# Dummy transposes and a reordered ScalarE queue at the opening of a feed-forward stage

**Profiler page.** The page is one execution under the profiler, slowest core; times in us unless marked ns, Lnnn a source line. Parts: engine busy times, 40 slices in busy tenths (PEclk is TensorE's granted clock), DMA queues, the critical chain, the costliest instruction groups (busy, mean ns, idle before and its releaser), DMA issues.

```text
span 255.9 us, 4942 instructions
## 1 busy us (share of the span) xinstructions
PE 237.8 (93%) x1539; PEld 163.5 (64%) x1539; DVE 184.0 (72%) x539; ACT 140.8 (55%) x263; POOL 82.1 (32%) x98
## 2 busy tenths in 40 slices
PE   5958999999999758899999999999999999999993
PEld 5857999999998736355465565564654654655541
DVE  1669889999977688477777787778778778756122
ACT  2321255777667336437648647657656666665640
POOL 8114577677625233033033033023123113210000
PEclk9999999999999996779999999999999999999999
DMA  7993226300000000000000000000000000000001
GB/s 150 240 197 127 82 85 215 158 4 0 3 0 3 0 1 4 0 0 21 3 22 21 0 21 21 0 21 21 6 15 21 19 1 21 21 0 21 22 15 29
DMA packets 18959, 10.25 MB, mean 40 GB/s; under 512 B 11950, under 2 KB 17710, under 8 KB 18816
## 3 DMA queue, kind: packets, MB, share of 16 engines
q1 hardware_dynamic: 16704, 8.88, 13.8%
q10 hardware_dynamic: 2112, 1.05, 2.0%
q0 software_dynamic: 128, 0.13, 0.2%
HBM read 5.86 MB, written 4.19 MB: 39 GB/s over the span
## 4 chain that ended last, share of the span: by engine, by line
PE 84%; DVE 6%; DMA 4%; issue 2%; ACT 2%; POOL 1%; ACTq 1%; DVEq 0%
PE ps L1028 24%; PE ps L1020 14%; PE ps L1021 12%; PE ps L892 8%; DMA x_sb<-in_x_dram 4%; PE ps L942 3%; PE ps L994 3%; PE ps L1040 3%; PE ps L956 3%; PE ps L888 2%; PE ps L873 2%; PE ps L1034 2%; PE ps L882 1%; PE ps L930 1%; PE ps L987 1%
## 5 line engine op out<-in xcount | busy, mean ns | idle before, releaser
L503 ACT ACTIVATE pt<-ps 128x1024 f32<-128x1024 f32 x64 | 64.4, 1024 | 52.9 <-PE ps L1021 52.0
L1028 PE MATMUL ps<-pt,w_sb 128*64 128x512 f32 x256 | 63.0, 615 | 0.0
L1020 PE MATMUL ps<-xhl,w_hh 128*128 128x512 f32 x124 | 54.2, 437 | 0.3 <-ACT pt L503 0.3
L1021 PE MATMUL ps<-xm,w_aug 82*128 82x512 f32 x124 | 51.2, 413 | 0.0
L366 POOL TENSOR_TENSOR rstd<-var,minus_half 128x4 f32<-128x4 f32 x16 | 16.1, 1007 | 105.4 <-DVE var L736 105.4
L1020 PEld LDWEIGHTS ps<-xhl,w_hh 128*128 128x128 f32 x124 | 24.2, 195 | 18.2 <-ACT pt L503 11.8
L1028 PEld LDWEIGHTS ps<-pt,w_sb 128*64 128x64 f32 x256 | 16.0, 140 | 29.7 <-issue 24.2
L1021 PEld LDWEIGHTS ps<-xm,w_aug 82*128 82x128 f32 x124 | 24.5, 198 | 4.9
L892 PE MATMUL ps<-w_bd,x_pt 128*128 128x128 f32 x192 | 25.3, 275 | 0.0
L892 PEld LDWEIGHTS ps<-w_bd,x_pt 128*128 128x128 f32 x192 | 24.6, 192 | 0.7
L743 DVE TENSOR_TENSOR xhl<-ps,xhl 64x256 fp32r<-64x256 f32 x32 | 13.5, 423 | 14.1 <-ACT xhl L488 13.5
(11 more groups left out here) (117 smaller groups left out, 397.1 us busy)
## 6 DMA issues: line engine op xcount, KB each, us to landing
residual_by_patch<-h_sb SPq DMA_DIRECT2D x8, 256.0 KB, 2.0
h<-residual_by_patch SPq DMA_DIRECT2D x1, 2048.0 KB, 7.8
out_dram<-xc SPq DMA_DIRECT2D x16, 128.0 KB, 2.0
x_sb<-in_x_dram ACTq DMA_DIRECT2D x4, 256.0 KB, 7.2
x_sb<-in_x_dram SPq DMA_DIRECT2D x4, 256.0 KB, 8.1
w_raw<-in_L_ffn_W_dram SPq DMA_DIRECT2D x2, 256.0 KB
posb<-in_L_tok_pos_embed_dram SPq DMA_DIRECT2D x1, 256.0 KB, 10.1
aug_raw<-in_L_ffn_W_dram SPq DMA_DIRECT2D x1, 256.0 KB
```

Source lines behind the costliest of these rows:

```text
L503: nc.scalar.activation(hid[:, pair], ps[:, at:at + 2, :], ACT.Gelu).then_inc(hid_ready, 1)
L1020: nc.tensor.matmul(ps[:, bank, :], w1_hh[:, e, :], xhl[p][:], start=True, stop=False)
L1021: mm = nc.tensor.matmul(ps[:, bank, :], w_aug[:, e * HID:(e + 1) * HID], xm[p][:], start=False, stop=True)
L1028: mm = nc.tensor.matmul(ps[k * E:(k + 1) * E, B_DOWN, :], w2_sb[:, 2 * pair + k, :], hid[:, pair, k, :], start=False, stop=(pair == 3), sk ...
```

**Timings so far.**

| what | value |
|---|---|
| time, median of 3 | 255.49 us (254.63 to 256.6) |
| profiled execution: own time, span | 257.65 us, 255.9 us |
| TensorE busy | 237.8 us, 93% |
| VectorE busy | 184.0 us, 72% |
| ScalarE busy | 140.8 us, 55% |
| GpSimd busy | 82.1 us, 32% |
| mean granted TensorE clock | 0.979 |
| share of the ending chain | TensorE 84%, VectorE 6%, DMA 4%, ScalarE 2% |

**Task.**

```python
h = h + ffn(layernorm(h), ...)

def ffn(x, Wg, bg, W1, b1, W2, b2):        # 8192 tokens, D=64, E=8 experts, H=128
    gate_scores = x @ Wg + bg
    _, idx = top_k(gate_scores, 2)
    mask = one_hot(idx, 8).sum(axis=-2)
    h = gelu(einsum('td,edh->teh', xf, W1) + b1, approximate=False)
    y = einsum('teh,ehd->ted', h, W2) + b2
    out = einsum('ted,te->td', y, mask)
```

**Patch.** In TensorE's queue, 17 instead of 3 fillers stand ahead of the first mask transpose; 6 new ones stand behind it and 8 behind the second. In ScalarE's queue, the copy that makes group 2's high parts (`tokens_high(2, 0)`) stands ahead of group 0's last gelu instead of behind it, and waits for TensorE's fourth up pair first. Every matmul, mask and result stays as it was.

```diff
@@ ScalarE
             squares(2, 0)
-            for pair in range(4):
+            for pair in range(3):
                 gelu(0, pair, False)
+            act.wait_ge(up_ps, 4)
             tokens_high(2, 0)
+            gelu(0, 3, False)
             mask_copy(1, 1)
             squares(3, 1)
@@ TensorE
             transpose2(1, 1)
             up_tokens(0, 0)
             up_tokens(0, 1)
-            keep_clock(3, B_YT)
+            keep_clock(17, B_YT)
             transpose_mask(0, 0)
+            keep_clock(6, B_YT)
             pe.wait_ge(xmx_ready, 1)
             pe.wait_ge(xmm_ready, 1)
             pe.wait_ge(xmm_first, 2)
@@ TensorE
             down(0, 0)
             down(0, 1)
             transpose_mask(1, 1)
+            keep_clock(8, B_YT)
             with pe.Fori(0, 6) as i:
                 group(2 * i + 1, 1)
```

**Effect.** Faster: a run takes 0.85% less time than it did.

| | before | after |
|---|---|---|
| time, median of 11 runs | 255.45 us (254.63 to 257.0) | 253.74 us (251.98 to 254.53) |
| ratio, 95% interval | | 0.9915 [0.9885, 0.9944] |
| profiled execution: own time, span | 257.65 us, 255.9 us | 254.04 us, 252.2 us |
| mean granted clock of it | 0.979 | 0.993 |

The kernel became 1.7 us faster. The two profiled executions differ by more: 3.7 us of span. The ratios in this text leave out executions over 1.5% above a kernel's fastest; medians and means are of all runs.

What follows compares the result with a forecast made beforehand. TensorE was taken to bound the feed-forward part, through its own work and clock. Gains of 3.1 + 1.4 less 0.1 for fillers made 4.4 us, so 251.1 us; predicted 251.2 us, range 250.0 to 254.8 us.

Steps and rivals of the forecast that it cites:

- 3.1 us from the third pair up to the second mask: Opening, third pair's up matmuls at 98.70 to second mask transpose at 106.1: at 2.4 GHz ends near 103.0, gaining 3.1 us.
- 1.4 us in group 1: Group 1, gate to third pair: 5.35 us against about 3.9 us for the same work in group 2, gaining 1.4 us.
- all the new fillers cost 0.1 us together: Opening gaps: fourteen more fillers move the first mask transpose 0.1 us at most, six and eight fit; together about 0.1 us.
- The step that failed most: Whole kernel: the 4.4 us summed from the opening and group 1 was taken off, giving 251.1 us.
- each fall follows a gap and that the change fills the gaps: Around the opening: two stretches at clock 0.5 follow mask gaps of 1.48 and 0.80 us, then 1.27 us; fillers fill these.
- The two terms of the forecast: 3.1 us from the third pair's up matmuls to the second mask transpose, and 1.4 us in group 1.
- ScalarE's new order no effect: ScalarE's queue: gives nothing, since the tokens' high parts come before the mask decides either way.
- The way in which the change could have lost time: Opening: clock falls anyway, fillers take 0.23 us each, eight 1.8 us where 1.3 were idle: 256.1 us; slower by over 1%: 0.04.

**Why the direction and the range held and the gain was 1.7 instead of 4.4 us.**

**The main cause: low clock taken off the ending chain.** In the profiled execution of before TensorE ran at 1.2 GHz from 98.4 to 105.2 us and from 108.6 to 112.1 us, both times in work that sets the end. In the profiled execution after the change it ran these matmuls at 2.4 GHz: eight records of down matmuls took 1.87 instead of 2.82 us, and from the first mask transpose to group 2's gate it took 8.90 instead of 11.94 us. The fillers do this. With all the new fillers and ScalarE's old order the kernel took 253.86 us at a mean clock of 0.991, with the new order and no added filler 255.24 us at 0.981, against 255.44 us at 0.981 before.

**The forecast had 3.1 us from the third pair up to the second mask, and 1.4 us in group 1: right for the execution they were read from.** They measured 3.0 and 1.5 us.

**The forecast let all the new fillers cost 0.1 us together: mis-sized, 0.9 us in the profiled execution.** The 17 fillers ahead of the first mask transpose were laid out for a gap at full clock. In the profiled execution of the changed kernel the clock was down from 91.7 to 95.1 us, in code that was not changed, so the matmuls ahead of the fillers ended late. The mask was complete at 95.70 us and transposed at 96.69. With 15 instead of 5 fillers in the earlier gap at 90 us the clock stayed up in the profiled execution and the same 17 held the mask up by 0.06 us; with ten of them behind a fall at 92 us it was 0.63 us. In before such a fall is nearly free: with three fillers a mask complete at 95.57 us was transposed at 95.63. The other two sets, of six and eight, cost nothing that the profile shows: from the second mask transpose to the gate behind it took 1.60 us without and with the eight.

**The step that failed most: the loss of one execution was taken for that of the median.** The forecast subtracted 4.4 us from 255.5 us, but the 4.4 us were read from an execution of 257.65 us, which is 2.2 us slower. A third profile of the unchanged kernel had its falls at 92.4 and 99.2 us, only the second of them on the ending chain, and a span of 252.0 instead of 255.9 us. Of these 3.9 us the opening made 3.0; the other 0.9 us came later at full clock, where a group took 9.32 instead of 9.40 us, and the cause of that is not known. Of 52 further runs of before only 8 have a span over 255 us. 18 have a mean clock above 0.983, with a median of 254.4 us; 30 have one from 0.976 to 0.983, with 255.6 us. A run whose low clock lies as in the third profile has little to win: its third pair of group 1 started at 110.63 us by the chain, that of the changed kernel at 110.04 us. In sizes: 0.8 of the missing 2.7 us are missing between the two profiled executions too (257.65 - 254.04 = 3.6 us, not 4.4). The other 1.9 us are the distance of these two executions from their medians, 2.2 us above for before and 0.3 us above for after.

**The forecast said that each fall follows a gap and that the change fills the gaps: only half right.** A gap did not decide on a fall. With the six and eight later fillers alone TensorE idled 1.47 us for the first mask in the profiled execution and kept its full clock, and the median was 253.06 us against 255.44 before. With the 17 alone it was also 253.06 us, against 254.74 before. By the means of all runs the first gained 1.9 us and the second 1.4 us. So either set brings about most of the gain; both together cut the slow end (highest run 254.53 us, against 255.63 and 257.1 with one set). The two terms of the forecast, added up from one trace, therefore overlap in the median; which falls each set prevents in which run was not traced. The Trainium skill, page "TensorE: Matmul & The Clock Gate", section "What's actually happening", says that the gate judges by a window that runs freely and doesn't start with the kernel, so the moment of a change varies from run to run. The traces agree that it varies: in unchanged code the first fall came at 98.4, 97.8 and 92.4 us in three executions of before. No run here shows that such a window is the reason.

**The forecast gave ScalarE's new order no effect: right within the noise.** Alone it measured a ratio of 0.9979 [0.9941, 1.0017].

**The way in which the change could have lost time** (the clock falls all the same and the fillers cost) did occur in part: with the 17 alone one execution took 3.34 us for them and the mask waited 1.6 us. It never made the median slower than before.

What stays open: which falls the other runs of each kernel had, since only their mean clocks and spans are known; what else makes runs of before differ, since 26 of the 52 have a mean clock of 0.979 or 0.980 and yet spans from 252.8 to 255.6 us; and how much of the median the hold-up costs, because the kernel with ten fillers (252.8 us, 1.9 us under its before) can't be told from the full change.

**What to carry to other kernels.**

When a gain is read from stretches of low clock, look at two or three executions of the kernel before, and subtract from the execution that the stretches were read from, not from the median. Price each low stretch by whether TensorE is on the ending chain there: here a fall in a stretch that waits for a mask was nearly free, until fillers took its slack. Fillers that just fill a gap at full clock overran it at half clock. Fewer of them shortened the hold-up (ten instead of 17: 0.63 instead of 0.99 us), and filling the earliest gap kept the clock at 0.996 or more in five of six runs; neither has been shown to make the kernel faster than the full change.

**What the runs showed of the hardware.**

- The same kernel on the same data had its first fall of the clock at 98.4, 97.8 and 92.4 us, with spans of 255.9, 255.4 and 252.0 us.
- An idle stretch of 1.47 us was followed by no fall in one execution; in another the clock fell at 91.7 us, 0.3 us behind a gap of 1.21 us, and that gap passed without a fall in others.
- A filler took 0.114 us at full clock (35 in 3.98 us), 17 of them took 2.02 us at full clock and 3.34 us with the clock down for most of them.
- Behind the opening, at a granted clock of 1.00, a group of 512 tokens took 9.39 or 9.40 us in two executions of before and 9.32 us in the third; the cause is not known.
